# Attention kernel on eight cores: turnings in pairs, output projections in the sum banks, fillers moved

## The diff under test

- In the first and third attention two groups of maxima are turned in one phase (`mt` 1 and `mt` 3 instead of 0, 1, 2, 3), and all four maxima phases come before the first `ex`.
- The value projections of the first two attentions are separate phases, with the copies in phases of their own (`v_copy`; the first attention's on DVE).
- The residual matmul of each stream goes into `obank[s]` in a phase `resid`, ahead of and behind the second `ot`. The output projection adds to it there, by feature halves `k`: each half waits for its own copy of `ao`, and serves both streams before the next half starts. The norms read `obank`.
- In the second attention the DVE set-up of the fp8 weights (`w8_setup`) is cut and placed earlier, and `ot` 0 is ahead of `pv` of blocks 2 and 3.
- Of the third attention, the masks' matmuls stand ahead of the wait for the copied `Qs`, one filler for each stream stands ahead of maxima phases 1, 2 and 3, and the two ahead of `mt` 0 are gone. In the three attention tails 23 fillers become 6 (without those of `ot` 0 and `z_t`).

```diff
-    values = [("vproj", a, s) for s in STREAMS] if a < 2 else []
+    values = [[("vproj", a, s, t) for t in range(ATT[a]["kt"])] for s in STREAMS] if a < 2 else [[], []]
+    copied = [("v_copy", a)] if a < 2 else []
...
     if ctx:
-        scores = maxima(0) + split(0) + maxima(1) + split(1) + values + maxima(2) + split(2) + mt(0) + ex(0, 0) + mt(1) + maxima(3) + split(3)
-        scores += ex(0, 1) + mt(2) + ex(1, 0) + mt(3) + ([("b_split",)] if a == 2 else []) + ex(1, 1) + pv(0, 0, 1)
+        scores = maxima(0) + split(0) + maxima(1) + split(1) + maxima(2) + split(2) + values[0] + maxima(3) + split(3) + values[1] + mt(1)
+        scores += ex(0, 0, 1) + copied + mt(3) + ex(1, 0) + ([("b_split",)] if a == 2 else []) + ex(1, 1) + pv(0, 0, 1)
         scores += [("o_t", a, 0)] + pv(1, 0, 1) + [("ot", a, 0)]
     else:
-        scores = maxima(1) + values[:1] + maxima(3) + split(1) + maxima(4) + mt(0) + ex(0, 0) + values[1:] + maxima(6) + split(2)
-        scores += mt(1) + ex(1, 0) + maxima(5) + ex(0, 1) + maxima(7) + split(3) + mt(2) + ex(1, 1) + pv(0, 0) + ex(2, 0) + pv(0, 1)
-        scores += pv(1, 0) + mt(3) + ex(3, 0) + [("w8_setup", 0)] + pv(1, 1) + [("o_t", a, 0)] + ex(2, 1) + ex(3, 1) + pv(2, 0, 1)
-        scores += [("ot", a, 0), ("w8_setup", 1)] + pv(3, 0, 1)
-    return stack + scores + [("o_t", a, 1), ("ot", a, 1), ("ao_t", a), ("oproj", a)]
+        scores = maxima(1) + values[0] + maxima(3) + split(1) + maxima(4) + mt(0) + values[1][:1] + ex(0, 0) + values[1][1:] + maxima(6) + split(2)
+        scores += mt(1) + maxima(5) + ex(1, 0) + copied + ex(0, 1) + mt(2) + maxima(7) + split(3) + [("w8_setup", 0)] + ex(1, 1)
+        scores += pv(0, 0) + ex(2, 0) + pv(0, 1) + pv(1, 0) + ex(3, 0) + pv(1, 1) + mt(3) + [("w8_setup", 1), ("o_t", a, 0), ("w8_setup", 2)]
+        scores += ex(2, 1) + ex(3, 1) + [("ot", a, 0)] + pv(2, 0, 1) + pv(3, 0, 1)
+    return stack + scores + [("o_t", a, 1), ("resid", a, 0), ("ot", a, 1), ("resid", a, 1), ("ao_t", a), ("oproj", a)]
...
-    + layernorm(2) + [("z_t", 2), ("ffn1", 0), ("mask_setup",), ("ffn1", 1), ("w8_setup", 2), ("ffn2",)]
+    + layernorm(2) + [("z_t", 2), ("ffn1", 0), ("mask_setup",), ("ffn1", 1), ("w8_setup", 3), ("ffn2",)]
...
-    if ph == ("oproj", 2):
-        return ["dve" if s == 0 else "act"]
...
 def on_scalar(a, g):
 
-    return g == 0 or a == 1 and g < 3
+    return g < 2 or a == 1 and g < 3
+
+
+def turned_with(a, g):
+
+    return (g - 1, g) if ATT[a]["ctx"] else (g,)
...
-    ('z_t', 0): (24, 0), ('q', 0): (4, 0), ('mx', 0, 0): (0, 1), ('mt', 0, 0): (2, 0), ('mt', 0, 3): (1, 0),
-    ('ot', 0, 1): (2, 0),
-    ('ao_t', 0): (4, 0), ('z_t', 1): (13, 0), ('k', 1): (8, 0), 
-    ('ot', 1, 1): (4, 0), ('ao_t', 1): (5, 0), ('z_t', 2): (13, 0), ('ffn1', 0): (7, 0),
+    ('z_t', 0): (24, 0), ('q', 0): (4, 0), ('mx', 0, 0): (0, 1), ('mt', 0, 3): (1, 0),
+    ('ot', 0, 1): (0, 0),
+    ('ao_t', 0): (1, 0), ('z_t', 1): (13, 0), ('k', 1): (8, 0), 
+    ('ot', 1, 1): (1, 0), ('ao_t', 1): (2, 0), ('z_t', 2): (13, 0), ('ffn1', 0): (7, 0),
     ('k', 2): (1, 0), ('x_add',): (6, 8), ('z_fp8',): (1, 0), ('ffn8',): (8, 0), ('z_t', 5): (17, 0), ('q', 2): (5, 0),
-    ('mt', 2, 0): (2, 0), ('mt', 2, 3): (1, 0), ('ot', 2, 0): (1, 0),
-    ('ot', 2, 1): (3, 0), ('ao_t', 2): (5, 0), ('z_t', 6): (13, 0), ('router',): (1, 0),
+    ('mt', 2, 3): (1, 0), ('mx', 2, 1): (1, 1), ('mx', 2, 2): (1, 1), ('mx', 2, 3): (1, 1), ('ot', 2, 0): (1, 0),
+    ('ot', 2, 1): (0, 0), ('ao_t', 2): (2, 0), ('z_t', 6): (13, 0), ('router',): (1, 0),
...
                         ins.then_inc(c.counted("dve_read", s), 1)
                 elif name == "mt" and not on_scalar(*ph[1:]):
                     eng.wait_ge(max_turned, 4 * ph[1] + ph[2] + 1)
-                    v.tensor_copy(max_t[:, ph[2], :], obank[1][:, 0:S]).then_inc(max_copied, 1)
+                    for i, gr in enumerate(turned_with(*ph[1:])):
+                        v.tensor_copy(max_t[:, gr, :], obank[1][:, i * S:(i + 1) * S]).then_inc(max_copied, 1)
+                elif ph == ("v_copy", 0):
+
+                    eng.wait_ge(v_full, 1)
+                    for s in STREAMS:
+                        v.tensor_copy(Vx[0][s][0:NK, 0, :, 0:HD], obank[0][0:NK, s * S:s * S + P].rearrange("p (h d) -> p h d", d=HD)).then_inc(v_copied, 1)
                 elif name == "o_t" and ph[2] == 0:
...
                     setup(v.tensor_scalar(mag, raw8, FP8_MAX, -FP8_MAX, ALU.min, ALU.max))
                     setup(v.tensor_scalar(large, mag, 0.5, None, ALU.mult))
                     setup(v.tensor_copy(f8, large, saturate=False))
                     setup(v.tensor_copy(large, f8))
-                elif ph == ("w8_setup", 2):
+                elif ph == ("w8_setup", 3):
                     setup(v.tensor_scalar(large, large, 2.0, None, ALU.mult))
                     setup(v.tensor_tensor(large, large, small, ALU.subtract))
...
                         keep_up(s, ph, free(s, ph))
+                    if a == 2:
+
+                        for s in STREAMS:
+                            mm(free(s, ph)[:, 0:2 * TT * NKP], ident_r[:, :], bias_qk[:, :, :].unsqueeze(2).to_broadcast([P, TT, 2, NKP]),
+                               start=True, stop=True, skip_group_check=True)
+                    for s in STREAMS:
                         if c.unread(s, ks):
                             eng.wait_ge(*c.reader(s, ks))
                         if c.unread(s, ("qs", a, i)):
                             eng.wait_ge(*c.reader(s, ("qs", a, i)))
-                    if a == 2:
-
-                        for s in STREAMS:
-                            mm(free(s, ph)[:, 0:2 * TT * NKP], ident_r[:, :], bias_qk[:, :, :].unsqueeze(2).to_broadcast([P, TT, 2, NKP]),
-                               start=True, stop=True, skip_group_check=True)
-
...
                                     fill(last, s, ph)
                 elif name == "mt":
-                    n = 4 * ph[1] + ph[2]
+                    new = turned_with(*ph[1:])
+                    n = 4 * ph[1] + new[0]
                     if n == 0:
                         eng.wait_ge(ident_ready, 1)
                     elif c.news("max_copied", 0, n):
                         eng.wait_ge(max_copied, n)
                     keep_up(0, ph, obank[1])
-                    eng.wait_ge(max_split, n + 1)
-                    for t in range(TT):
-                        last = mm(obank[1][:, tile(t)], mpad[:, ph[2], t, :], ident_r[:, :], start=True, stop=True)
-                    last.then_inc(max_turned, 1)
+                    eng.wait_ge(max_split, n + len(new))
+                    for i, gr in enumerate(new):
+                        for t in range(TT):
+                            last = mm(obank[1][:, tile(2 * i + t)], mpad[:, gr, t, :], ident_r[:, :], start=True, stop=True)
+                    last.then_inc(max_turned, len(new))
...
+                elif name == "resid":
+                    a, s = ph[1:]
+                    if a < 2:
+                        if c.news("resid_ready", s, a + 1):
+                            eng.wait_ge(sems["resid_ready"][s], a + 1)
+                    elif c.news("x_biased", s, 3):
+                        eng.wait_ge(sems["x_biased"][s], 3)
+
+                    for t in STREAMS:
+                        if c.news(f"o_read_{s}", t, a + 1):
+                            eng.wait_ge(sems[f"o_read_{s}"][t], a + 1)
+                    mm(obank[s][:, 0:D], ident, (R if a < 2 else X)[:, s, :], start=True, stop=False, skip_group_check=True)
                 elif name == "oproj":
                     a = ph[1]
                     wo = ATT[a]["w"] + "o"
                     weights_of(wo)
-
-                    for s in STREAMS:
-                        b = free(s, ph)
-                        if a < 2:
-                            if c.news("resid_ready", s, a + 1):
-                                eng.wait_ge(sems["resid_ready"][s], a + 1)
-                        elif c.news("x_biased", s, 3):
-                            eng.wait_ge(sems["x_biased"][s], 3)
-                        mm(b[:, 0:D], ident, (R if a < 2 else X)[:, s, :], start=True, stop=False)
-                    for s in STREAMS:
-                        if c.unread(s, ("ao_t", a)):
-                            eng.wait_ge(*c.reader(s, ("ao_t", a)))
-                    for s in STREAMS:
-                        b = free(s, ph)
-                        fill(project(b[:, 0:D], lambda k: ao[:, k, tile(s)], lambda k: W(wo, k, 0, D), first=False), s, ph)
+                    for k in range(KC):
+                        if c.unread(k, ("ao_t", a)):
+                            eng.wait_ge(*c.reader(k, ("ao_t", a)))
+                        for s in STREAMS:
+                            last = mm(obank[s][:, 0:D], ao[:, k, tile(s)], W(wo, k, 0, D), start=False, stop=k == KC - 1, skip_group_check=True)
+                            if k == KC - 1:
+                                last.then_inc(c.counted("o_full", s), 1)
```

(33 more changed lines are left out.)

22 lines of the change are left out of this document (9 added, 13 removed).

## What the kernel has to compute

```python
x = x + _L0_xattn_ref(_layernorm(x), ctx, ...)       # attention over ctx (77 rows), self attention, feed-forward
x = x + _L0_ffn_ref(_layernorm(x), weight, bias)     # x and weight clipped and rounded to fp8 e4m3
x = x + _L1_xattn_ref(_layernorm(x), ctx, ctx, mask) # the third attention, masked, over ctx
x = x + _L1_ffn_ref(_layernorm(x), ...)              # 8 experts, the best 2 weighted
...
def _mha(x, ctx, ...):                               # 16 heads of 16, 256 rows, 256 features, fp32
    probs = softmax(q @ k.T / 4 + mask)
    return probs @ v
def _self_output(h, residual, w, b, g, be):
    h = h @ w + b + residual
    return (h - mean(h)) * rsqrt(var(h) + 1e-5) * g + be
```

## Baseline

| | before |
|---|---|
| time, median of 3 (lowest to highest) | 136.57 us (136.56 to 136.57) |
| the profiled execution's own time | 136.56 us |
| its span on the slowest core | 134.7 us |
| spans of the eight cores | 133.9 to 134.7 us |
| granted TensorE clock | 1.0 on seven cores, 0.997 on one |
| busy: PE, DVE, ACT, POOL | 125.5, 83.2, 61.8, 49.7 us |
| share of the chain that ended last: PE, DVE, issue, ACT, POOL, DMA | 61, 24, 4, 3, 3, 3% |

### One profiled run, no edit

How to read it: one execution, slowest core, us unless ns; L and a number is a source line. 1 busy time by engine, 2 the same in 40 slices (tenths; PEclk the granted TensorE clock), 3 DMA queues, 4 the chain that set the end, 5 groups by cost and what they waited for, 6 DMA issues and landing times.

```text
span 134.7 us, 2655 instructions; the slowest of 8 cores (133.9 to 134.7 us)
## 1 busy us (share of the span) xinstructions
PE 125.5 (93%) x998; PEld 103.6 (77%) x998; DVE 83.2 (62%) x250; ACT 61.8 (46%) x137; POOL 49.7 (37%) x93
## 2 busy tenths in 40 slices
PE   6987999999999999998999998899999999999990
PEld 6877986488898776646979997799787658887680
DVE  2426275356356985547584999763284386669872
ACT  4324537659377288753345804557414452050100
POOL 8600433605998551000380002426012699840000
PEclk9999999999999999999999999999999999999999
DMA  3999999830000008900000000000000000000002
GB/s 108 168 313 251 303 363 317 282 122 0 0 0 0 7 0 287 342 1 0 0 0 5 0 0 0 0 5 0 2 0 0 5 0 0 0 0 0 5 0 78
DMA packets 3920, 9.98 MB, mean 74 GB/s; under 512 B 1247, under 2 KB 2244, under 8 KB 3268
## 3 DMA queue, kind: packets, MB, share of 16 engines
q1 hardware_dynamic: 3764, 9.80, 23.0%
q10 hardware_dynamic: 144, 0.02, 0.2%
HBM read 9.55 MB, written 0.26 MB: 73 GB/s over the span
## 4 chain that ended last, share of the span: by engine, by line
PE 61%; DVE 24%; issue 4%; ACT 3%; POOL 3%; DMA 3%; DVEq 0%; POOLq 0%; ACTq 0%
PE ring L1181 11%; PE ring L1171 6%; PE obank L1192 5%; PE ring L1292 5%; PE ring L1287 4%; PE ring L1319 3%; PE ring L1351 3%; PE ring L1359 3%; DMA X<-in_x 3%; PE ring L1220 2%; PE obank L1181 2%; DVE stats L834 2%; PE obank L1334 2%; PE ring L1322 2%; PE ring L1406 2%
## 5 line engine op out<-in xcount | busy, mean ns | idle before, releaser
L1171 PE MATMUL ring<-busy 128*128 128x256 f32 x154 | 26.1, 316 | 1.8 <-POOL busy L502 1.1
L1171 PEld LDWEIGHTS ring<-busy 128*128 128x128 f32 x154 | 22.2, 212 | 3.0 <-POOL busy L502 1.1
L715 ACT ACTIVATE probs<-ring 77x512 f32<-77x512 f32 (+1 forms) x32 | 17.4, 593 | 6.8 <-PE ring L1359 6.5
L948 DVE TENSOR_REDUCE mxv<-ring 128x2 f32<-128x512 f32 x16 | 9.9, 684 | 1.9 <-PE ring L1322 1.9
L658 ACT ACTIVATE q_hi<-ring,col 128x256 fp32r<-128x256 f32 (+1 forms) x12 | 5.1, 426 | 11.8 <-PE ring L1181 11.5
L529 POOL TENSOR_TENSOR rstd<-mv,half_neg 128x1 f32<-128x1 f32 x6 | 3.3, 552 | 19.1 <-DVE mv L839 19.1
L547 POOL CAST mpad<-mxv 128x8 fp32r<-128x8 f32 x12 | 2.4, 197 | 21.3 <-DVE mxv L946 15.8
L566 POOL TENSOR_TENSOR w_lo<-w,w_hi 128x512 fp32r<-128x512 f32 x8 | 10.2, 1304 | 0.0
L921 DVE SCALAR_TENSOR_TENSOR q_lo<-ring,col,q_hi 128x256 fp32r<-128x256 f32 (+1 forms) x12 | 4.9, 418 | 7.9 <-ACT q_hi L658 7.7
L531 POOL TENSOR_TENSOR rstd<-mv,half_neg 128x2 f32<-128x2 f32 x4 | 2.8, 701 | 18.1 <-DVE mv L846 18.1
L946 DVE TENSOR_REDUCE mxv<-ring 128x4 f32<-128x308 f32 x16 | 6.8, 472 | 4.2 <-PE ring L1319 3.9
(11 more groups left out here) (215 smaller groups left out, 295.0 us busy)
## 6 DMA issues: line engine op xcount, KB each, us to landing
w<-in_weights SPq DMA_DIRECT2D x4, 1024.0 KB, 11.6
w<-in_weights SPq DMA_DIRECT2D x6, 256.0 KB, 8.5
w<-in_weights SPq DMA_DIRECT2D x2, 768.0 KB, 11.8
row<-in_rows SPq DMA_DIRECT2D x1, 1408.0 KB, 9.4
X<-in_x SPq DMA_DIRECT2D x1, 256.0 KB, 3.7
w_raw<-in_w_t SPq DMA_DIRECT2D x1, 256.0 KB
out<-X SPq DMA_DIRECT2D x2, 128.0 KB, 1.8
ctx_raw<-in_ctx SPq DMA_DIRECT2D x1, 77.0 KB
```

What stands on the lines that cost most here:

```text
L715: a_.activation(probs[s][0:np_, 2 * (gb % 2) + row_half(s, ph[3]), :], b[0:np_, :], ACT.Exp, scale=QSCALE).then_inc(c.counted("act_read", ...
L948: ins = v.tensor_reduce(mxv[:, gr, :, p, ph[2] // 2 % 2], b[:, :].rearrange("p (t k) -> p t k", t=TT), AX.X, ALU.max)
L1171: mm(b[:, 0:2 * P], busy[:, 0:P], busy[:, :], start=True, stop=True)
```

## On the chip

The kernel now needs 0.89% less time.

| | before, same session | after |
|---|---|---|
| time, median (lowest to highest), 17 runs each | 136.66 us (136.41 to 137.20) | 135.21 us (134.98 to 138.05) |
| ratio of after to before | | 0.9911, 95% interval 0.9886 to 0.9935 |
| spans of the cores in the profiled execution | 133.9 to 134.7 us | 132.5 to 133.2 us, one at 134.9 us |
| its own time | 136.56 us | 136.75 us |
| busy PE, DVE, ACT, POOL on the slowest core | 125.5, 83.2, 61.8, 49.7 us | 122.8, 82.4, 61.1, 50.6 us |

The account below looks back on a forecast made before the run. TensorE was taken to be on the path through nearly all attention stages, taking turns with VectorE in the tails; -0.7 - 0.2 - 0.75 + 0.5 - 0.1 = -1.25 us gave 135.3 us, between 134.3 and 136.2 us.

Parts of the forecast that it names:

- The set-up out of the tail: Second attention's tail: with VectorE's fp8 set-up earlier, the division can start near 61.3 us, about 0.7 us saved.
- the turning back beside it: Second attention: the first turning back, ahead of the last weighted sums, fills a wait for the exponentials, 0.2 us or so saved.
- The three tails at 0.25 us each: All attention tails: residual matmuls moved away start the projection about 0.4 us earlier; with statistics queuing, 0.75 us saved in all.
- The pairs of turnings, 0.1 us in all: Two attentions: paired turnings save perhaps 0.2 us in each, but exponentials start later, so 0.1 us saved in all.
- The new order in the second attention's scores: Second attention's groups: the new order appears only as a risk, losing 0.5 us.
- The fillers, 0.5 us net: Third attention: six fillers added, two removed, at 0.118 us each, 0.5 us lost as TensorE has no idle time.
- The way to the other side: ScalarE limits, new order loses, set-up holds up copies: savings eaten, near 136.9 us; chance of slower 0.08.
- its first part: First and third attention: with all maxima ahead of the first exponential, ScalarE becomes the limit, at 0.6 us each.

## Review

### Why the prediction came out right in its sum, and where its steps missed

**The main cause.** TensorE is on the path through the score stages, and it waited there for copies of the turned maxima. The change gives it fewer such waits, or other work in them: pairs of turnings in the first attention, whose scores took 0.76 us less, and a different order in the second (-0.44 us, about half of it a wait for a copy). Besides, VectorE's fp8 set-up no longer holds up the division in the second attention's tail (-0.80 us). Against that stand six new fillers in the third attention, whose scores grew by 0.50 us. With smaller terms the cores' work from the first maxima on shrank by 1.42 us (115.33 to 113.91 us), and the time by a ratio of 0.9911 (0.9886 to 0.9935), from 136.66 to 135.21 us. The forecast was 135.3 us, but by other shares: three of its terms missed, two by too much and one by too little, and the new order in the second attention was not in it at all. That the sum came out right is luck in part.

**The set-up out of the tail: right; the turning back beside it: eaten.** The forecast was 0.7 us for an earlier division and 0.2 us for the first turning back in a wait. The tail gave 0.80 us and the weighted sums ahead of it nothing (7.92 to 7.94 us). With set-up and turning back put back, the kernel took 136.64 us, its work 1.06 us more, of which 0.68 us in the tail, where TensorE idled 0.46 us for a division that stood behind the set-up, and 0.39 us in the weighted sums. So the turning back in the wait was worth more than the 0.2 us, but the new order also put the last turning of maxima right ahead of the exponent phase that needs it, where TensorE's weight load waits 0.36 us for the copy. The forecast's sum has no term for that.

**The three tails at 0.25 us each: missed.** The forecast took the residual matmuls out of the way: "I count 0.25 us for each tail, 0.75 us in all". The first and third tail came out at +0.05 and -0.07 us. With all three tails as they were, only in the new banks (residuals behind the last transposition, projection stream by stream, the fillers back), the kernel took 135.42 us and its work 0.10 us less than the changed one. Two things were mis-sized. First, the residual covered a wait: without it TensorE stands 0.44 us for the copy of `ao`, so only 0.26 to 0.32 us of 0.86 us was free, and in the first tail 0.19 us was lost again, since the early residual takes longer than the fillers it replaced and delays the second turning back. Second, the projection by halves finishes both streams close together: stream 0's statistics start 1.57 us after the projection, with the streams one after the other 1.14 us, so stream 1's statistics wait on VectorE for stream 0's. With the projection stream by stream instead, the work was 0.41 us less than in the changed kernel (113.50 us); so the halves cost 0.10 us for each tail, and 0.10 us in the last stretch. The queue had been seen in the forecast, but its price had not been worked out with the chain behind it: in the changed kernel GpSimd and VectorE serve the two streams back to back (1.10 us and 1.08 us for both), so it is stream 1's chain that counts.

**The pairs of turnings, 0.1 us in all: missed, far too small.** The forecast said "perhaps 0.2 us in each of two attentions, but the exponentials start later, so I count 0.1 us in all". In the first attention it was 0.76 us. With its turnings one by one again, copies on VectorE, the first attention's scores took 0.88 us more, and the time was that of before (136.61 us, ratio 0.9999, with 0.38 us of it elsewhere and unexplained). The step that failed is the price of a pair, which the forecast took from no row. The timeline of before shows the scores' matmuls (L1351) for 0.46 us and those of the subtraction (L1359) 0.59 us after their start; the "busy" time in between hides a wait for the copy, which only the weight load's row has, at 0.37 us. Single turnings have four such waits and pairs two, which makes 0.72 us up to the subtractions; the turnings themselves save another 0.29 us in pairs, and what follows the subtractions the rest of 1.31 us. The later exponentials did cost something: the weighted sums took 2.35 instead of 1.92 us. Two fillers ahead of the first attention's first turning are gone as well, about 0.24 us by the forecast's own price, and the forecast has no term for them; what they gave wasn't measured. The third attention gained nothing from its pairs: none of its subtractions waits for a copy, before or after, as its mask matmuls stand in between, and without the six new fillers its scores took 11.66 us against 11.86 us before, about what the two fillers gone there cost.

**The new order in the second attention's scores: not in the sum**, other than as a risk of 0.5 us. It gave 0.44 us. With the old order there, the kernel took 135.65 us, and the stretch from the first turning to the first weighted sums 6.70 instead of 6.26 us. Of that 0.26 us is the same mechanism: half of the value projection between the first turning and its exponent phase hides the copy, for which TensorE otherwise waits 0.25 us. The other 0.19 us came with the third turning ahead of the last maxima phase, in a gap of TensorE. A maxima phase behind the second turning gave nothing, as there was no wait to hide.

**The fillers, 0.5 us net: right in price, and their use missed.** Without the six fillers the stretch was 0.70 us shorter; less the two that are gone ahead of the first turning, about 0.5 us net. The forecast took them for loss only. But without them one or two cores fell to 1.2 GHz just behind the maxima, in three runs of four, and the kernel took 141.6 to 142.1 us; the run in which every core kept its clock took 134.68 us. The Trainium skill ("TensorE: Matmul & The Clock Gate", section "What's actually happening") says that the gate knows two levels, 1.2 and 2.4 GHz, set by the engine's recent activity. The two levels agree with these traces (0.50 and 1.00 by row); that the engine's activity decides agrees too, as far as four runs without the six fillers show it. The profile's busy share did not foretell it, though: ahead of the fall it shows TensorE busy 1.00 us in 1.00 us, on the core that fell and on one that didn't.

**The way to the other side** (ScalarE as the limit in two attentions, the new order a loss, the set-up in the way) did not come true; only its first part showed, at 0.43 us in the first attention's weighted sums. In the third attention they took 1.92 us before and after.

### What to carry to other kernels

In a stage where TensorE seems busy throughout, compare the starts of its groups with the length of their matmuls, and look at the idle time of its weight loads: a matmul that can only start once another engine has copied something hides a wait. Pairing such steps, or moving independent matmuls between them, was worth more here than taking the residual out of three tails; putting a turning right ahead of its user brought such a wait back. Before work is moved out of a gap, ask what it covered; and where two streams share an engine behind a product, let them end apart. Fillers have to be priced at both levels of the clock: here they cost 0.70 us in every run, and without them about 7 us were lost in three runs of four.

### What the runs showed of the hardware that was not expected

- The granted clock fell on single cores, not on a whole die: with the six fillers gone, on core 7, on core 2, and on cores 4 and 7, each to a mean of 0.939, with the fall at about 100.2 us on the profiled core and the return at about 117.3 us, worked out from the rows with 0.60 and 0.87.
- It fell at a stretch in which the profile shows no idle time of TensorE. In the first attention, with single turnings and the second copy on ScalarE, it fell on core 0 after a stretch in which TensorE was busy for 0.35 us of 1 us; five cores of eight fell there and three did not, with the same program.
- A copy of 0.38 us on ScalarE, behind two exponentials, started 1.08 us after its turning, where VectorE's copy of the same started after 0.48 us; TensorE idled 0.68 us for it.
- Four 128x128 turnings in a row took 0.57 and 0.49 us to the start of the next group in the first attention; the same turnings two by two took 0.35 + 0.37 us and 0.36 + 0.27 us. A pair saves 0.14 to 0.15 us of TensorE's time besides the wait.
- A wait of 0.25 to 0.38 us for a copy shows as idle time in the rows of TensorE's weight loads; in these stretches the matmul rows show 0.15 us of it at most.
- One copy moved from ScalarE to VectorE in the first attention was followed, 70 us later, by a start of one VectorE instruction that was 0.38 us late, on every core. What did it stays open.
